# Expert loop of a routed feed-forward block: VectorE adds half a tile's answers ahead of that step's lower parts, and GpSimd sends each half on its own

## The chip, the cores and the metric

The kernel runs on one core of one Trainium2 chip. Its engines are TensorE (PE in the profile), VectorE (DVE), ScalarE (ACT), GpSimd (POOL) and SyncE (SP); each runs its own list of instructions in order, and they wait for one another through semaphores. The metric is the time of one execution on the device in microseconds; lower is better.

## The reference

An image batch `x` (4 x 256 x 64 x 64) goes through two layers. The first is a group norm and a 3 x 3 local attention, the second a windowed sum with learned gates and then a feed-forward block with eight experts, of which each of the 16384 tokens takes two. The change lies in that block. For a token `t` of 256 numbers it computes:

```python
logits = tokens.astype(jnp.float32) @ router_w.astype(jnp.float32).T
probs = jax.nn.softmax(logits, axis=-1)
rw, re = jax.lax.top_k(probs, TOP_K)
if TOP_K > 1:
    rw = rw / jnp.maximum(rw.sum(-1, keepdims=True), 1e-12)
...
for e in range(E):
    h = jax.nn.gelu(tokens @ w1[e] + b1[e], approximate=False)
    y = h @ w2[e] + b2[e]
    out = out + combine[:, e:e + 1] * y
```

with `w1[e]` and `w2[e]` of 256 x 256 and `combine` holding `rw` at the two chosen experts. All is float32.

## The kernel before

The kernel has three loops. The token loop (to about 900 us) computes everything up to the routing and writes each token's row, twice, to a buffer `sent` in HBM, sorted by expert. The **expert loop** (about 905 to 1417 us) runs over 71 tiles of 512 such rows, each tile with one expert, and sends every row's `y` to its place in the buffer `answers`. The output loop (to the end) fetches `answers`, combines and writes the result.

The expert loop is written once for each engine, and the order in which an engine's instructions stand in the code is the order in which it runs them. A step of the loop works on several tiles: `L` loads one (SyncE), `X` is the tile that is transposed, two tiles behind it stands `H`, the first product, and one tile behind that `Y`, the second product and the answers. A step is, engine by engine, in order:

- TensorE (`expert_loop_tensor`): `first` for the two halves of the hidden features of tile `H` (12 matmuls of 128 x 512, L1681), `turn` for tile `X` (8 transposes, L1666, into `xT_bank`), `second` for the two halves of the rows of tile `Y` (24 matmuls of 256 columns, L1698, into `y_bank[0]` and `y_bank[1]`). To keep float32's precision with a faster product, each operand is split into a high part and a lower part (the rest), and three products of the parts are summed. So `first` needs `xh` and `xl`, and `second` needs `hh` and `hl` of its tile, which were made one step earlier.
- ScalarE (`expert_loop_scalar`): copies of the next tile's weights `w1hs`, `w1ls`, `b1s`; Gelu of `h_bank` to `hid` (L1741, both halves; each waits for the `hl` of the tile before, which reads `hid`); `xh` (L1747, a copy of `xT_bank` to the high part); `hh` (L1752).
- VectorE (`expert_loop_vector`): `dest_i` (L1766, the rows' target numbers as integers, tile `Y`), `dest` (L1773, tile `X`), `xl` = `xT_bank` - `xh` for two halves (L1778), `hl` = `hid` - `hh` for two halves (L1783), a register load of the tile's expert number (L1609, `entry`), and `yy` = `y_bank` + `b2` for two halves (L1795).
- GpSimd (`expert_loop_gpsimd`): four indirect DMAs, one for each quarter of tile `Y` (128 rows of 1 KB), from `yy` to `answers` (L1648). Ahead of them it waits through the helper `alone` for `dest_int` (`dest_i` is there) and for `y_taken[0]` and `y_taken[1]` (both `yy` are there). `alone` is one `wait_ge` for each and then an increment of a semaphore on GpSimd itself.
- SyncE: the load `xin` of tile `L`, behind the transposes of the tile that used the buffer before.

`y_taken` is also what lets `second` write `y_bank` again. `yy` and `dest_i` have three buffers (`YB`), `xin` three, `xh`, `xl`, `hh`, `hl` two, `hid`, `xT_bank`, `h_bank` and `y_bank` one of each half. In the profile some buffers carry the name of a tensor whose space they share: `m_bank` is `xT_bank` or `h_bank`, `s_bank` is `y_bank`, `band` and `w_s` are the parts of `w2`, `b_all` holds the biases.

Of the kernel before, what the change touches and what calls it, by code (L numbers as in the profile page):

```python
# [88 lines left out]
def hybrid(nc, x, wqT, wkT, wvT, wo, bq, bk, bv, bo, wpT, bp, wg, rwT, w1, b1, w2, b2, out):  # L89
    f32 = mybir.dt.float32  # L90
# [4 lines left out]
    ALU = mybir.AluOpType  # L95
# [3 lines left out]
    P = 128  # L99
    NI, C, H, W = x.shape  # L100
    CC = C // P
# [4 lines left out]
    KT = BT // P  # L106
# [8 lines left out]
    E = rwT.shape[1]  # L115
# [13 lines left out]
    with ctx:  # L129
        def sb(name, shape, dt=f32):  # L130
            return ctx.enter_context(nc.sbuf_tensor(name, shape, dt))

        def sem(name):
            return ctx.enter_context(nc.semaphore(name))

        def sig(name, order):
            return Signal(sem(name), order)
# [50 lines left out]
        expert_i = sb("expert_i", [P, NJ], i32)  # L188
# [116 lines left out]
        def leave(eng, part):  # L305
            eng.sem_inc(left[part], 1)  # L306

        def enter(eng, part):
            eng.wait_ge(left[part], 5)
# [306 lines left out]
        def alone(eng, *waits):  # L616


            for s, v in waits:
                eng.wait_ge(s, v)  # L620
            eng.sem_inc(passed, 1)
# [16 lines left out]
        def column(ap, at):  # L638
            return ap[:, at:at + 1] if isinstance(at, int) else ap[:, bass.ds(at, 1)]
# [919 lines left out]
        b2_in = sem("b2_in")  # L1559
# [7 lines left out]
        def eb(name, shape, dt=f32):  # L1567
            return loop2.enter_context(nc.sbuf_tensor(name, shape, dt))

        b2_all = eb("b2_all", [P, E, C])  # L1570
        XIN = 3
        YB = 3
# [5 lines left out]
        hid = eb("hid", [P, CC, BT])  # L1578
        hh = eb("hh", [P, 2, CC, BT], f32r)
        hl = eb("hl", [P, 2, CC, BT], f32r)  # L1580
        yy = eb("yy", [P, YB, KT, C])
# [10 lines left out]
        hh_ready = [sig(f"hh_ready{i}", f"Hh{i}") for i in range(2)]  # L1592
        hl_ready = [sig(f"hl_ready{i}", f"Hl{i}") for i in range(2)]
        y_full = [sig(f"y_full{i}", f"Yf{i}") for i in range(2)]
        y_taken = [sig(f"y_taken{i}", f"Yt{i}") for i in range(2)]
        w_ready = sig("w_ready", "Hw")
        dest_ready = sig("dest_ready", "Xd")
        dest_int = sig("dest_int", "Yd")
        rows_in = [sem(f"rows_in{i}") for i in range(XIN)]
        rows_out = [sem(f"rows_out{i}") for i in range(YB)]  # L1600
        xT_bank, h_bank, y_bank = m_bank[0:2], m_bank[2:4], s_bank

        def tiles_loop(eng, n, body):
            for off in range(-3, n + 2):
                body(Iteration(None, off, n))

        def entry(eng, table, at, top):
            src = table[0:1, at:at + 1] if isinstance(at, int) else table[0:1, bass.ds(at, 1)]
            return eng.value_load(src, min_val=0, max_val=top)  # L1609
# [29 lines left out]
        def expert_loop_gpsimd(eng):  # L1639
            enter(eng, 1)  # L1640
            def body(it):
                if it.runs("Y"):

                    slot = it.block("Y") % YB
                    alone(eng, (dest_int.sem, dest_int.count(it, "Yd")),
                          *((y.sem, y.count(it, f"Yt{i}")) for i, y in enumerate(y_taken)))
                    for k in range(KT):
                        eng.indirect_dma_start(  # L1648
                            answers, bass.IndirectOffsetOnAxis(dest_i[:, slot, k:k + 1], 0),
                            yy[:, slot, k, :], None).then_inc(rows_out[slot], 16)  # L1650
            tiles_loop(eng, NJ, body)
            for i in range(YB):
                eng.wait_ge(rows_out[i], 16 * KT * ((NJ - i + YB - 1) // YB))
            leave(eng, 2)
# [102 lines left out]
        def expert_loop_vector(eng):  # L1757
            enter(eng, 1)
            def body(it):
                if it.runs("Y"):  # L1760

                    slot = it.block("Y") % YB
                    if it.block("Y") >= YB:
                        eng.wait_ge(rows_out[slot], it.block("Y") // YB * 16 * KT)
                    dest_ready.wait(eng, it.before().before().before(), "Xd")
                    eng.tensor_copy(dest_i[:, slot, :], dest[:, it.block("Y") % 4, :]).then_inc(dest_int.sem, 1)  # L1766
                if it.runs("X"):
                    par, at_ = it.parity("X"), it.block("X")
                    slot = at_ % XIN
                    eng.wait_ge(rows_in[slot], at_ // XIN * 16 + 16)  # L1770
                    dest_int.wait(eng, it.before(), "Yd")

                    eng.scalar_tensor_tensor(dest[:, at_ % 4, :], xin[:, slot, :, C + 1], column(expert_f, at_),  # L1773
                                             xin[:, slot, :, C], ALU.not_equal, ALU.add)\
                       .then_inc(dest_ready.sem, 1)
                    for c in range(CC):
                        xh_ready[c].wait(eng, it, f"Xh{c}")
                        eng.tensor_tensor(xl[:, par, c, :], xT_bank[c][:, :], xh[:, par, c, :].bitcast(f32),  # L1778
                                          ALU.subtract).then_inc(xl_ready[c].sem, 1)
                if it.runs("H"):  # L1780
                    for f in range(CC):
                        hh_ready[f].wait(eng, it, f"Hh{f}")
                        eng.tensor_tensor(hl[:, it.parity("H"), f, :], hid[:, f, :],  # L1783
                                          hh[:, it.parity("H"), f, :].bitcast(f32),
                                          ALU.subtract).then_inc(hl_ready[f].sem, 1)
                if it.runs("Y"):
                    slot = it.block("Y") % YB
                    e = entry(eng, expert_i, it.block("Y"), E - 1)
                    if it.block("Y") >= YB:
                        eng.wait_ge(rows_out[slot], it.block("Y") // YB * 16 * KT)  # L1790
                    if it.block("Y") == 0:
                        eng.wait_ge(b2_in, 16)
                    for half in range(2):
                        y_full[half].wait(eng, it, f"Yf{half}")
                        eng.tensor_tensor(yy[:, slot, 2 * half:2 * half + 2, :],  # L1795
                                          y_bank[half][:, :].rearrange("p (k c) -> p k c", k=2),
                                          b2_all[:, bass.ds(e, 1), :].broadcast_to([P, 2, C]),
                                          ALU.add).then_inc(y_taken[half].sem, 1)
            tiles_loop(eng, NJ, body)
            leave(eng, 2)  # L1800

# [169 lines left out]
```

## Time and profile before

| | us |
|---|---|
| three runs | 1598.2, 1592.33, 1595.22; median 1595.22 |
| the profiled execution | 1586.54 |
| its span, first to last instruction | 1584.8 |
| TensorE busy | 1306.3 (82%) |
| VectorE busy | 1067.5 (67%) |
| ScalarE busy | 993.9 (63%) |
| GpSimd busy | 685.3 (43%) |

The profile is of one execution. "Busy" is an engine's time in instructions that compute or, for GpSimd, that issue an indirect DMA. A row of a timeline has the start and the duration of an instruction (or of a few alike, one behind the other) in us from the span's start, the engine, the line, the operation, what is written and read, and in brackets how long the engine was idle before it and what is inferred to have ended that: "issue" when no wait of the profile explains it, "remote" when a signal of another engine came that the profile can't put to one instruction.

### The profile page before, as it was taken

The numbers are of one execution on the slowest core, as the hardware profiler recorded it, in microseconds if no ns is written. First come the engines' busy times: TensorE is split into PE (matmuls) and PEld (weight loads), VectorE is DVE, ScalarE is ACT, GpSimd is POOL, SyncE is SP. The second block draws the span as 40 slices with busy tenths as digits, with TensorE's granted clock in tenths as the row PEclk, the third lists the DMA queues.
The fourth block names the chain that finished last, engine by engine and source line by source line (L and its number), as shares of the span: only waits on it lengthen the run. The fifth ranks groups of instructions, "written<-read, shape, count | busy, mean of one in ns | idle before, by whom it ended". The sixth has DMA issues, their size and how long they took to land. (4 is left out here: it accounts for less than half of the span.)

```text
span 1584.8 us, 28465 instructions
## 1 busy us (share of the span) xinstructions
PE 1306.3 (82%) x8512; PEld 1134.9 (72%) x8512; DVE 1067.5 (67%) x3716; ACT 993.9 (63%) x2116; POOL 685.3 (43%) x770
## 2 busy tenths in 40 slices
PE   2999989899999999999985199999999999944333
PEld 2788778787787887888874188888888888833323
DVE  5487778787787777777776555655655555537765
ACT  2677778686777787787764276666666666622222
POOL 3115454544454453554434426655555565550000
PEclk7999999999999999999997599999999999985555
DMA  7524353535352222322212554444444444539998
GB/s 269 181 83 142 110 150 102 167 88 164 92 163 88 84 94 77 103 95 71 81 45 77 201 174 160 150 152 154 157 156 145 158 150 149 170 142 399 420 419 342
DMA packets 116678, 250.67 MB, mean 158 GB/s; under 512 B 39985, under 2 KB 53041, under 8 KB 112177
## 3 DMA queue, kind: packets, MB, share of 16 engines
q1 hardware_dynamic: 81776, 158.88, 30.7%
q0 software_dynamic: 25920, 71.08, 12.7%
q10 hardware_dynamic: 8832, 18.89, 3.1%
q8 instruction: 73, 1.20, 0.3%
q14 instruction: 77, 0.62, 0.1%
HBM read 136.27 MB, written 116.75 MB: 160 GB/s over the span
## 5 line engine op out<-in xcount | busy, mean ns | idle before, releaser
L1648 POOL DMA_INDIRECT answers<-yy,dest_i x284 | 285.9, 1007 | 232.5 <-DVE dest_i L1766 159.0
L1511 POOL DMA_INDIRECT sent<-tn,slot_s x256 | 275.5, 1076 | 214.2 <-DVE slot_s L1327 140.9
L1778 DVE TENSOR_TENSOR xl<-m_bank,xh 128x512 fp32r<-128x512 f32 x142 | 94.2, 688 | 146.1 <-issue 96.7
L1741 ACT ACTIVATE hid<-m_bank,b1s 128x512 f32<-128x512 f32 x142 | 93.8, 686 | 129.3 <-issue 91.4
L1698 PE MATMUL s_bank<-band,hh 128*128 x568 | 164.3, 289 | 5.3 <-DVE yy L1795 3.1
L776 PE MATMUL o_bank<-vv,at 128*128 128x256 f32 x512 | 140.9, 398 | 32.2 <-ACT at L964 15.9
L1698 PE MATMUL s_bank<-band,hl 128*128 x568 | 157.8, 278 | 1.0 <-issue 1.0
L1698 PE MATMUL s_bank<-w_s,hh 128*128 x568 | 157.9, 278 | 0.0
L1876 PE MATMUL m_bank<-ident,tot 128*128 128x128 f32 x256 | 62.2, 424 | 111.5 <-ACT fin L1890 82.2
L1503 POOL TENSOR_TENSOR rs<-ve,halves 128x4 f32<-128x4 f32 x64 | 64.8, 1019 | 198.1 <-DVE ve L1172 198.1
L744 PE MATMUL m_bank<-wvo,band 128*128 128x258 f32 x792 | 134.6, 306 | 13.1 <-DVE band L1312 10.7
L1876 PEld LDWEIGHTS m_bank<-ident,tot 128*128 128x128 f32 x256 | 50.2, 223 | 123.3 <-issue 97.4
L1795 DVE TENSOR_TENSOR yy<-s_bank,b_all 128x512 f32<-128x512 f32 x142 | 91.8, 685 | 64.1 <-remote 62.9
L744 PEld LDWEIGHTS m_bank<-wvo,band 128*128 128x128 f32 x792 | 108.8, 194 | 28.9 <-issue 27.2
L1890 ACT ACTIVATE fin<-m_bank 128x512 f32<-128x512 f32 x64 | 35.3, 595 | 145.1 <-DMA out_x<-fin 109.7
L744 PE MATMUL s_bank<-band,rT 128*128 128x256 f32 x768 | 124.4, 298 | 0.0
L776 PEld LDWEIGHTS o_bank<-vv,at 128*128 128x128 f32 x512 | 88.9, 192 | 47.0 <-ACT at L964 35.2
L1681 PE MATMUL m_bank<-xl,w1hs 128*128 128x512 f32 x284 | 112.0, 394 | 11.9 <-issue 11.8
L1681 PE MATMUL m_bank<-xh,w1ls 128*128 128x512 f32 x284 | 111.9, 394 | 4.0 <-issue 4.0
L1698 PEld LDWEIGHTS s_bank<-band,hh 128*128 128x128 f32 x568 | 106.7, 188 | 10.1 <-issue 9.9
L1681 PE MATMUL m_bank<-xh,w1hs 128*128 128x512 f32 x284 | 112.5, 396 | 0.7 <-issue 0.7
L1747 ACT ACTIVATE xh<-m_bank 128x512 fp32r<-128x512 f32 x142 | 80.2, 600 | 42.7 <-remote 33.0
(212 smaller groups left out, 3561.8 us busy)
## 6 DMA issues: line engine op xcount, KB each, us to landing
xin<-sent SPq DMA_DIRECT2D x71, 516.0 KB
got<-answers SPq DMA_DIRECT2D x32, 1024.0 KB, 8.2
xs<-in_x SPq DMA_DIRECT2D x32, 512.0 KB, 8.4
raw<-in_x SPq DMA_DIRECT2D x32, 512.0 KB
residual<-tt SPq DMA_DIRECT2D x32, 512.0 KB
res<-residual SPq DMA_DIRECT2D x32, 512.0 KB
out_x<-fin ACTq DMA_DIRECT2D x32, 512.0 KB, 8.8
answers<-yy,dest_i POOLq DMA_INDIRECT x284
```

What stands on the lines that cost most here:

```text
L744: last = eng.matmul(dst, lhs(i, c), rhs(j, c), start=(n == 0), stop=(n == len(passes) - 1))
L776: last = eng.matmul(o_bank[:, 0:C], at[:, k % 2, j, :], vv[:, value_slot(it.block("B"), k + j), 0:C], start=(j == 0), stop=(j == 1))
L1503: eng.tensor_tensor(rs[:, n, :], ve[:, n, :], halves[:, 0, 0:KT], ALU.pow).then_inc(root.sem, 1)
L1511: eng.indirect_dma_start(sent, bass.IndirectOffsetOnAxis(slot_s[:, par, j, k:k + 1], 0), tn[:, par, k, :], None).then_inc(scattered[par], 16)
L1648: eng.indirect_dma_start(answers, bass.IndirectOffsetOnAxis(dest_i[:, slot, k:k + 1], 0), yy[:, slot, k, :], None).then_inc(rows_out[slot] ...
L1681: last = eng.matmul(h_bank[f][:, :], w[:, par, c, fs], xx[:, par, c, :], start=(n == 0), stop=(n == 3 * CC - 1))
L1698: last = eng.matmul(y_bank[half][:, k * C:(k + 1) * C], hx[:, par, f, ts], rhs, start=(n == 0), stop=(n == 3 * CC - 1))
L1741: eng.activation(hid[:, f, :], h_bank[f][:, :], ACT.Gelu, bias=b1s[:, par, f:f + 1])\
L1747: eng.activation(xh[:, it.parity("X"), c, :], xT_bank[c][:, :], ACT.Copy)\
L1778: eng.tensor_tensor(xl[:, par, c, :], xT_bank[c][:, :], xh[:, par, c, :].bitcast(f32), ALU.subtract).then_inc(xl_ready[c].sem, 1)
L1795: eng.tensor_tensor(yy[:, slot, 2 * half:2 * half + 2, :], y_bank[half][:, :].rearrange("p (k c) -> p k c", k=2), b2_all[:, bass.ds(e, 1), ...
L1876: last = eng.transpose(m_bank[c][:, k * P:(k + 1) * P], tot[:, par, k, c * P:(c + 1) * P], ident[:, :])
```

## The change

VectorE's step is written in another order. The load of the expert number and `yy` of half 0 (`answer(0)`) come directly behind `xl`, then both `hl` (`lower`), then `yy` of half 1 (`answer(1)`). GpSimd waits for `dest_int` and for half 0, sends that half's two quarters, waits for half 1, and sends the other two. The waits on the semaphores and their counts are those of before, only placed elsewhere; the lists of TensorE, ScalarE and SyncE are the same.

```diff
@@ expert_loop_gpsimd
                     slot = it.block("Y") % YB
-                    alone(eng, (dest_int.sem, dest_int.count(it, "Yd")),
-                          *((y.sem, y.count(it, f"Yt{i}")) for i, y in enumerate(y_taken)))
                     for k in range(KT):
+                        half = k // 2
+                        if k == 0:
+                            alone(eng, (dest_int.sem, dest_int.count(it, "Yd")))
+                        if k % 2 == 0:
+                            alone(eng, (y_taken[half].sem, y_taken[half].count(it, f"Yt{half}")))
                         eng.indirect_dma_start(
@@ expert_loop_vector
+                if it.runs("Y"):
+                    e = entry(eng, expert_i, it.block("Y"), E - 1)
+                    answer(0)
                 if it.runs("H"):
...
+                    lower(0)
+                    lower(1)
                 if it.runs("Y"):
...
+                    answer(1)
             tiles_loop(eng, NJ, body)
```

VectorE, one step in the middle of the expert loop, before (`m_bank` is `xT_bank`, `s_bank` is `y_bank`, `b_all` the biases; the row "ISA" at L1795 is the wait for the buffer of `yy`):

```order
L1766 CAST dest_i<-dest 128x4 [waits dest_ready,rows_out0]
L1773 SCALAR_TENSOR_TENSOR dest<-xin,expert_f 128x4 [waits dest_int,rows_in0]
L1778 TENSOR_TENSOR xl<-m_bank,xh 128x512 [waits xh_ready0]
L1778 TENSOR_TENSOR xl<-m_bank,xh 128x512 [waits xh_ready1]
L1783 TENSOR_TENSOR hl<-hid,hh 128x512 [waits hh_ready0]
L1783 TENSOR_TENSOR hl<-hid,hh 128x512 [waits hh_ready1]
L1609 TENSOR_LOAD expert_i
L1609 ISA x2
L1795 ISA [waits y_full0,rows_out0]
L1795 TENSOR_TENSOR yy<-s_bank,b_all 128x512
L1795 TENSOR_TENSOR yy<-s_bank,b_all 128x512 [waits y_full1]
```

The same step of VectorE in the changed kernel:

```order
L1769 CAST dest_i<-dest 128x4 [waits dest_ready,rows_out0]
L1776 SCALAR_TENSOR_TENSOR dest<-xin,expert_f 128x4 [waits dest_int,rows_in0]
L1781 TENSOR_TENSOR xl<-m_bank,xh 128x512 [waits xh_ready0]
L1781 TENSOR_TENSOR xl<-m_bank,xh 128x512 [waits xh_ready1]
L1609 TENSOR_LOAD expert_i
L1609 ISA x2
L1797 ISA [waits y_full0,rows_out0]
L1797 TENSOR_TENSOR yy<-s_bank,b_all 128x512
L1785 TENSOR_TENSOR hl<-hid,hh 128x512 [waits hh_ready0]
L1785 TENSOR_TENSOR hl<-hid,hh 128x512 [waits hh_ready1]
L1797 TENSOR_TENSOR yy<-s_bank,b_all 128x512 [waits y_full1]
```

The two `hl` now stand between the two `yy`, and the register load behind `xl`.

GpSimd, two tiles in the middle of the loop, before:

```order
L1648 DMA answers<-yy,dest_i 48128x256 [waits y_taken1,dest_int,y_taken0]
L1648 DMA answers<-yy,dest_i 48128x256 x3
L1648 DMA answers<-yy,dest_i 48128x256 [waits y_taken1,dest_int,y_taken0]
L1648 DMA answers<-yy,dest_i 48128x256 x3
```

The same two tiles of GpSimd in the changed kernel:

```order
L1651 DMA answers<-yy,dest_i 48128x256 [waits dest_int,y_taken0]
L1651 DMA answers<-yy,dest_i 48128x256
L1651 DMA answers<-yy,dest_i 48128x256 [waits y_taken1]
L1651 DMA answers<-yy,dest_i 48128x256
L1651 DMA answers<-yy,dest_i 48128x256 [waits dest_int,y_taken0]
L1651 DMA answers<-yy,dest_i 48128x256
L1651 DMA answers<-yy,dest_i 48128x256 [waits y_taken1]
L1651 DMA answers<-yy,dest_i 48128x256
```

The wait for half 1 has moved from the first of a tile's sends to the third.

## Rows read from the trace of the kernel before

**Rows 1.** Costliest groups: line, engine, operation, count | busy, mean ns | idle, releaser.

```profile
L1795 DVE TENSOR_TENSOR yy<-s_bank,b_all 128x512 f32<-128x512 f32 x142 | 91.8, 685 | 64.1 <-remote 62.9
```

**Rows 2.** Table by stage, the expert loop's middle: busy us of each engine.

```profile
core 0: us, PE busy (x) PEld busy (x) DVE busy (x) ACT busy (x) POOL busy (x), PEclk, DMA share, GB/s
930.00:1390.00 460.00, 437.21 (x2928) 389.33 (x2927) 266.41 (x532) 301.98 (x598) 267.53 (x267) 1.00 0.47 154
```

**Rows 3.** Waits of 930 to 1390: who, for whom, us in total, times, longest.

```profile
POOL answers L1648 <- DVE dest_i L1766: 124.5, 52, 4.7
...
DVE yy L1795 <- remote: 57.1, 33, 3.3
```

**Rows 4.** Timeline of GpSimd, one cycle: start, us, operation, idle before.

```profile
1006.43 0.95 POOL L1648 DMA_INDIRECT answers<-yy,dest_i  x1 [3.35 <-DVE dest_i L1766]
1007.69 1.14 POOL L1648 DMA_INDIRECT answers<-yy,dest_i  x1 [0.30 <-issue]
...
1011.65 0.96 POOL L1648 DMA_INDIRECT answers<-yy,dest_i  x1 [0.30 <-issue]
...
1015.44 0.96 POOL L1648 DMA_INDIRECT answers<-yy,dest_i  x1 [0.30 <-issue]
1020.30 0.96 POOL L1648 DMA_INDIRECT answers<-yy,dest_i  x1 [3.91 <-DVE dest_i L1766]
```

**Rows 5.** Timeline of VectorE in the same cycle.

```profile
1007.32 1.28 DVE L1783 TENSOR_TENSOR hl<-hid,hh 128x512 fp32r<-128x512 f32 x2
...
1009.72 0.34 DVE L1766 CAST dest_i<-dest 128x4 int32<-128x4 f32 x1
...
1014.23 0.69 DVE L1778 TENSOR_TENSOR xl<-m_bank,xh 128x512 fp32r<-128x512 f32 x1 [0.75 <-issue]
1014.84 1.32 DVE L1783 TENSOR_TENSOR hl<-hid,hh 128x512 fp32r<-128x512 f32 x2
1018.12 1.29 DVE L1795 TENSOR_TENSOR yy<-s_bank,b_all 128x512 f32<-128x512 f32 x2 [1.96 <-remote]
```

**Rows 6.** Timeline of TensorE in the same cycle.

```profile
1010.87 1.03 PE L1666 MATMUL m_bank<-ident,xin 128*128 128x128 f32 x8
...
1014.45 0.28 PE L1698 MATMUL s_bank<-band,hl 128*128 x1
...
1019.19 0.37 PE L1698 MATMUL s_bank<-band,hh 128*128 x1
```

**Rows 7.** Timeline of ScalarE in the same cycle.

```profile
1013.60 0.60 ACT L1747 ACTIVATE xh<-m_bank 128x512 fp32r<-128x512 f32 x1 [0.84 <-remote]
...
1018.20 1.26 ACT L1741 ACTIVATE hid<-m_bank,b1s 128x512 f32<-128x512 f32 x2 [1.83 <-issue]
```

**Rows 8.** Timeline of GpSimd, an earlier cycle.

```profile
936.20 0.96 POOL L1648 DMA_INDIRECT answers<-yy,dest_i  x1 [2.48 <-DVE dest_i L1766]
...
945.22 0.96 POOL L1648 DMA_INDIRECT answers<-yy,dest_i  x1 [0.30 <-issue]
950.89 0.95 POOL L1648 DMA_INDIRECT answers<-yy,dest_i  x1 [4.71 <-DVE dest_i L1766]
```

**Rows 9.** Timeline of TensorE in that earlier cycle.

```profile
941.13 1.03 PE L1666 MATMUL m_bank<-ident,xin 128*128 128x128 f32 x8
```

**Rows 10.** Timeline of ScalarE in that earlier cycle.

```profile
946.23 0.60 ACT L1747 ACTIVATE xh<-m_bank 128x512 fp32r<-128x512 f32 x1 [0.85 <-remote]
```

**Rows 11.** Timeline of VectorE in that earlier cycle.

```profile
946.86 0.69 DVE L1778 TENSOR_TENSOR xl<-m_bank,xh 128x512 fp32r<-128x512 f32 x1 [0.76 <-issue]
...
948.72 1.29 DVE L1795 TENSOR_TENSOR yy<-s_bank,b_all 128x512 f32<-128x512 f32 x2
```

**Rows 12.** Timeline of GpSimd, a later stretch.

```profile
1117.41 0.96 POOL L1648 DMA_INDIRECT answers<-yy,dest_i  x1 [3.91 <-DVE dest_i L1766]
...
1129.87 0.96 POOL L1648 DMA_INDIRECT answers<-yy,dest_i  x1 [1.28 <-DVE dest_i L1766]
...
1143.85 0.96 POOL L1648 DMA_INDIRECT answers<-yy,dest_i  x1 [3.63 <-DVE dest_i L1766]
```

**Rows 13.** Line 1609 (the expert number), 1000 to 1020: VectorE's sequencer, ns.

```profile
L1609 DVEq TENSOR_LOAD <-expert_i x3: 300/304/315, 1001.4 to 1015.3; - x3
```

More of the change, by code:

```diff
@@ L1779, in body @@
                                           ALU.subtract).then_inc(xl_ready[c].sem, 1)
-                if it.runs("H"):
[L1781 to L1785, printed above, removed]
-                if it.runs("Y"):
[L1787 to L1798, printed above, removed]
@@ new lines, in lower, with answer @@
+                def lower(f):
+                    hh_ready[f].wait(eng, it, f"Hh{f}")
+                    eng.tensor_tensor(hl[:, it.parity("H"), f, :], hid[:, f, :],
+                                      hh[:, it.parity("H"), f, :].bitcast(f32),
+                                      ALU.subtract).then_inc(hl_ready[f].sem, 1)
+                def answer(half):
+                    slot = it.block("Y") % YB
+                    if half == 0:
+                        if it.block("Y") >= YB:
+                            eng.wait_ge(rows_out[slot], it.block("Y") // YB * 16 * KT)
+                        if it.block("Y") == 0:
+                            eng.wait_ge(b2_in, 16)
+                    y_full[half].wait(eng, it, f"Yf{half}")
+                    eng.tensor_tensor(yy[:, slot, 2 * half:2 * half + 2, :],
+                                      y_bank[half][:, :].rearrange("p (k c) -> p k c", k=2),
+                                      b2_all[:, bass.ds(e, 1), :].broadcast_to([P, 2, C]),
+                                      ALU.add).then_inc(y_taken[half].sem, 1)
```

## The prediction

> **What bounds the kernel now.** I read the page's costliest groups first, then the table by stage, the waits of the expert loop, and last the timelines of GpSimd, VectorE, ScalarE and TensorE over one stretch of it. The change touches the expert loop alone, so the stage is 930 to 1390 us. There TensorE is busy 437 of 460 us at the full granted clock, VectorE 266 and GpSimd 268 [rows 2]: TensorE is nearly full, and a gain can come only out of its 23 idle us and of the matmuls that run late. The waits name two things: VectorE's add `yy` (the answers) waits 33 times, 57.1 us in all, for "remote", and GpSimd's sends wait 124.5 us [rows 3]. That second wait is put down to the cast `dest_i`, but the cast ran at 1009.72, some 10 us ahead of the sends at 1020.30; of the three signals that a tile's sends wait for, the last is the second `yy` [rows 4, 5].
>
> The timelines show the pattern. GpSimd sends eight quarter tiles without a pause, the fifth (the first of the next tile, at 1011.65) after the same 0.30 us gap as the others, and then sits idle for 3.91 us: from 1006.43 to 1020.30, one cycle of two tiles takes 13.87 us [rows 4]. (1390 - 930) / 13.87 gives 33 cycles, as many as `yy` has waits. In the middle of the pause `yy` starts, at 1018.12 [rows 5], although TensorE's last matmul for it began at 1014.45 and took 0.28 [rows 6]: it was ready 3.4 us earlier. The last send began at 1015.44 [rows 4]. I read it thus, and it is an inference from these times: **signals of TensorE that fall into the later part of a run of sends arrive only after the run's end**, here 2.68 us after the last send's start. I call this moment the release R. The next run starts 2.18 us after R: 1.29 for the two `yy` [rows 5] and 0.89 from their end to the send at 1020.30. The loop closes: 9.01 (first to last send) + 2.68 + 2.18 = 13.87.
>
> Signals from the earlier part of a run are not held as long. The transposes begun at 1010.87 end at 1011.90, which is run + 5.47 [rows 4, 6], and the copy `xh` of their second half starts at 1013.60, run + 7.17, after 0.84 us of "remote" and well ahead of R [rows 7].
>
> **The change, part by part.**
>
> *The first half's add comes first, and its sends need not wait for the second.* At R VectorE adds half 0 first, as before, but GpSimd may send on it alone. One `yy` is 0.685 [rows 1], so the first send moves from R + 2.18 to R + 0.685 + 0.89 = R + 1.57: 0.61 earlier, and with 33 cycles **-20 us**. Before, the lower parts `hl` stand ahead of `yy`, but they ran at 1014.84, under the wait [rows 5], so moving them saves nothing by itself.
>
> *The lower parts now stand behind it.* Two `hl` take 1.28 to 1.32 [rows 5], and TensorE's second product of the next step waits for both. Before, they were done by R, and that product started at 1019.19, R + 1.07 [rows 6]. Now they end at about R + 0.685 + 1.3 = R + 2.0. TensorE is 0.9 us later against R, and as the sends start 0.61 earlier, **1.5 us later against the run of sends**. ScalarE's next Gelu waits for `hl` too, since it overwrites `hid`: in the trace it starts at 1018.20, R + 0.08 [rows 7], now at about R + 1.4.
>
> *What that shift costs.* The trace holds one run with such a shift, only smaller. In the run that starts at 936.20 the transposes began at 941.13 and ended 1.03 later, at run + 5.96 [rows 8, 9]: 0.5 us later than in the run above. Yet the second `xh` started at 946.23, run + 10.03 instead of + 7.17 [rows 10], its `xl` at 946.86, `yy` at 948.72 [rows 11], and GpSimd's idle time was 4.71 instead of 3.91 [rows 8]: +0.80 in that cycle. Under a shift of 1.5 us the transposes end at about run + 7, inside the held part. Then `xh` (0.60 [rows 10]) and `xl` (0.69 [rows 11]) of each half that was held come behind R and ahead of `yy` in VectorE's order. If half 1 alone is held: 0.60 + 0.69 = 1.29, less the 0.61, +0.68 a cycle, +22 us. If both are: 2 x 0.60 + 0.69 = 1.89, less 0.61, +1.28, +42 us. If the Gelu ahead of them on ScalarE is held as well, some 0.65 more (two take 1.26 [rows 7]): +1.93, +64 us. I take the middle of the first two, +0.98 a cycle, **+32 us**: it is near the one measured run, which with a third of the shift already stood at +0.80.
>
> *Small terms.* The register load of the tile's expert number, which stood between `hl` and `yy`, now stands between `xl` and `yy`: 0.30 for the load [rows 13] and some more for the steps behind it. While `yy` waits for R it costs nothing, and beside the 0.69 of `xl` on the engine little; I take 0, and at most 0.5 x 33 = 17 us where nothing covers it, which would only lengthen a slower case. Could it be a gain? No, since nothing is taken away. GpSimd's extra waits (three in place of one) cost nothing by the rows: the fifth send, behind such a wait, has the same 0.30 gap [rows 4]. Behind GpSimd's new wait for half 1 only that half's two sends are queued; behind VectorE's wait for half 0 now stand `hl` too, and so the second product and the Gelu. SyncE's loads of rows wait for the transposes and shift with them. At the ends of the loop single steps of this size move, 1 us either way. The other loops are untouched.
>
> A send beside `hl` can be longer: at 1007.69 it took 1.14, beside `hl` at 1007.32, where others take 0.96; at 1015.44, beside `hl` at 1014.84, it stayed 0.96 [rows 4, 5]. The Trainium skill, page "SBUF — State Buffer", section "SBUF: two separate sides", says that VectorE with two SBUF inputs and a GpSimd operation that reads SBUF take one shared port pair under an exclusive lock, and whoever comes second waits for the whole instruction. The trace agrees in part, with 0.18 us. By that rule the change, which puts `hl` under the first sends of a run, would add about 0.2 x 33 = 6 us; the sum above stands without it.
>
> **Rivals.**
>
> *The shift is harmless.* If the second `xl` still starts ahead of R, the -0.61 stands alone, the cycle is 13.26, and the time is 1595 - 20 = 1575. For it: in the usual run `xl` starts at 1014.23, 3.9 us ahead of R [rows 5], and the shift is 1.5. Against it: the run from 936.20, where 0.5 us moved `xl` by 2.9. This is the case that turns the sign, and it decides from the point at which the second `xl` starts sooner than the last send's start + 2.68. Chance 0.15.
>
> *The runs break up.* With half 1 behind `hl`, GpSimd may pause after two sends, and TensorE's signals get through in the pauses. The trace shows one stretch of broken runs: the 16 sends from 1117.41 on have pauses of up to 1.28 among them, and the next begins at 1143.85 [rows 12]: four tiles in 26.44, 6.61 a tile against 6.93. Over 66 tiles that is -21 us, and -10 if it holds for half of them: 1574 to 1585. Against it: in the sum half 1's `yy` ends at R + 2.6, ahead of the third send at R + 1.57 + 2 x 1.26 = R + 4.1. Chance 0.13.
>
> *Gain and delay cancel.* One half's `xh` and `xl` held by only half their length cost the 0.61 that the early send gains: 1595. So it would also be if the sends come no earlier (the change not doing what it says) because SyncE or the next add sets the pace. Chance 0.14.
>
> **How the numbers follow.** The profiled execution took 1586.54 us (its span 1584.8), 8.7 below the median of 1595.22. The sum gives 1586.5 + 32 = 1618.5 on it, and 1627 on the median; all times of the cases are on the median. About 0.5% (8 us) is what a measurement of this kernel can tell from no change. The forecast (+22 to +64) has 0.58, the rivals 0.15, 0.13 and 0.14. The forecast's own range is 1617 to 1659. The range for 8 in 10 reaches from 1576, which takes in the broken runs and the edge of the harmless shift, to 1650, which leaves out the case in which the Gelu is held in every cycle. Faster by over 0.5%: 0.28, within: 0.14, slower: 0.58.
>
> **What would show it.** Right: runs of eight sends stay, with the first send some 1.6 us after the start of half 0's `yy`; the second product starts right behind the second `hl`; the second `xl` starts later than the last send + 2.68; cycles are near 14.8 us. Wrong: cycles near 13.3 with `xl` done while `yy` still waits (first rival), or pauses among the eight sends and 6.4 to 6.6 us a tile (second). The reading of held signals itself falls if, in the later part of a run of sends, TensorE's signals are acted on without delay.

## The result, and the profile after

The changed kernel takes 1612.15 us (median of 10 runs, 1605.43 to 1621.72), the kernel before beside it 1594.97 (10 runs): a ratio of 1.0108, 95% interval 1.0084 to 1.0131. It is **17 us slower**. The forecast was slower, at 1627 with a range of 1576 to 1650: the sign came as forecast, and the forecast amount (+32) was nearly twice the measured one. The result lies below the forecast's own range, 1617 to 1659; the wider range holds it because that range took in the rivals.

The profiled execution took 1611.2 us, 24.7 more than that of before. Not all of this is the change's. The first matmul of the expert loop starts at 921.14, against 914.01 before, behind code that is the same in both; the first load of the output loop starts at 1442.52 against 1417.79. So the expert loop takes 521.4 instead of 503.8 us: +17.6, as much as the medians differ.

The page's costliest groups and the table by stage for the changed kernel (columns as in [rows 1] and [rows 2]; the loads' timeline is SyncE's):

```profile
L1651 POOL DMA_INDIRECT answers<-yy,dest_i x284 | 287.0, 1011 | 249.4 <-DVE yy L1797 173.3
L1701 PE MATMUL s_bank<-band,hh 128*128 x568 | 164.7, 290 | 29.7 <-DVE hl L1785 22.8
L1797 DVE TENSOR_TENSOR yy<-s_bank,b_all 128x512 f32<-128x512 f32 x142 | 97.7, 688 | 33.2 <-remote 23.0
```

```profile
930.00:1390.00 460.00, 426.87 (x2811) 375.75 (x2811) 259.31 (x512) 290.92 (x576) 256.02 (x253) 1.00 0.46 147
```

```profile
1442.52 1.27 SPq L1843 DMA_DIRECT2D got<-answers  x3
```

TensorE is busy 427 of the 460 us instead of 437. `yy` waits less than before (33.2 us against 64.1 in [rows 1]), and yet GpSimd waits for `yy`: it is no longer the signal from TensorE that comes last, but work that now stands ahead of `yy`. And the second product has a wait that was not there before, 22.8 us for `hl`.

One cycle of two tiles shows what stands there. GpSimd in the changed kernel, the cycle that answers to [rows 4]:

```profile
1007.44 1.24 POOL L1651 DMA_INDIRECT answers<-yy,dest_i  x1 [4.28 <-DVE yy L1797]
...
1011.51 1.06 POOL L1651 DMA_INDIRECT answers<-yy,dest_i  x1 [0.30 <-DVE yy L1797]
...
1016.67 0.96 POOL L1651 DMA_INDIRECT answers<-yy,dest_i  x1 [0.30 <-issue]
1021.87 1.24 POOL L1651 DMA_INDIRECT answers<-yy,dest_i  x1 [4.25 <-DVE yy L1797]
```

VectorE in it, and then ScalarE (compare [rows 5] and [rows 7]):

```profile
1018.14 0.69 DVE L1781 TENSOR_TENSOR xl<-m_bank,xh 128x512 fp32r<-128x512 f32 x1 [4.93 <-issue]
1019.55 0.69 DVE L1781 TENSOR_TENSOR xl<-m_bank,xh 128x512 fp32r<-128x512 f32 x1 [0.73 <-ACT xh L1750]
1020.39 0.69 DVE L1797 TENSOR_TENSOR yy<-s_bank,b_all 128x512 f32<-128x512 f32 x1
1020.99 1.28 DVE L1785 TENSOR_TENSOR hl<-hid,hh 128x512 fp32r<-128x512 f32 x2
```

```profile
1016.06 0.69 ACT L1744 ACTIVATE hid<-m_bank,b1s 128x512 f32<-128x512 f32 x1 [2.09 <-remote]
1017.51 0.60 ACT L1750 ACTIVATE xh<-m_bank 128x512 fp32r<-128x512 f32 x1 [0.76 <-remote]
1018.92 0.60 ACT L1750 ACTIVATE xh<-m_bank 128x512 fp32r<-128x512 f32 x1 [0.82 <-remote]
```

And TensorE (compare [rows 6]):

```profile
1013.74 1.03 PE L1669 MATMUL m_bank<-ident,xin 128*128 128x128 f32 x8
...
1022.48 0.38 PE L1701 MATMUL s_bank<-band,hh 128*128 x1 [1.16 <-DVE hl L1785]
```

The transposes end at 1013.74 + 1.03 = 1014.77, 7.33 us after the run's start. Their two halves reach ScalarE at 1017.51 and 1018.92, the second `xl` runs until 1020.24, and only then does `yy` start. TensorE's second product starts 0.21 behind the end of the second `hl`. The cycle takes 1021.87 - 1007.44 = 14.43 us.

### The profile page after: what moved, and what is told of

Read it like the earlier page. It is cut to its first block and busy times, and to the rows that moved or that the text cites. A ratio compares the mean times of both kernels' runs of the same rounds, so it can differ in the third digit from the quotient of the medians.

```text
span 1609.4 us, 28536 instructions
## 1 busy us (share of the span) xinstructions
PE 1325.7 (82%) x8512; PEld 1145.9 (71%) x8512; DVE 1069.2 (66%) x3716; ACT 993.3 (62%) x2116; POOL 687.6 (43%) x770
## 5 line engine op out<-in xcount | busy, mean ns | idle before, releaser
L1701 PE MATMUL s_bank<-band,hh 128*128 x568 | 164.7, 290 | 29.7 <-DVE hl L1785 22.8
L776 PE MATMUL o_bank<-vv,at 128*128 128x256 f32 x512 | 146.7, 411 | 23.1 <-ACT at L964 12.9
L1797 DVE TENSOR_TENSOR yy<-s_bank,b_all 128x512 f32<-128x512 f32 x142 | 97.7, 688 | 33.2 <-remote 23.0
L1701 PEld LDWEIGHTS s_bank<-w_s,hh 128*128 128x128 f32 x568 | 106.8, 188 | 3.1 <-issue 2.9
```

What stands on the lines that cost most here:

```text
L776: last = eng.matmul(o_bank[:, 0:C], at[:, k % 2, j, :], vv[:, value_slot(it.block("B"), k + j), 0:C], start=(j == 0), stop=(j == 1))
L1701: last = eng.matmul(y_bank[half][:, k * C:(k + 1) * C], hx[:, par, f, ts], rhs, start=(n == 0), stop=(n == 3 * CC - 1))
L1797: eng.tensor_tensor(yy[:, slot, 2 * half:2 * half + 2, :], y_bank[half][:, :].rearrange("p (k c) -> p k c", k=2), b2_all[:, bass.ds(e, 1), ...
```

## The experiments

The runs below were taken in four groups, on three chips; there the kernel before itself takes 1627.69 to 1632.03 us. In a profile of the kernel before taken in one of the groups (`before_again`), the first matmul of the expert loop starts at 941.84 instead of 914.01, and a step takes 7.06 instead of 6.94. So times are compared within a group only. For the expert loop I use the **mean step**: the start of the first matmul of `first` in step 65 less that in step 5, over 60. A step is one tile, so a cycle of two tiles is two steps.

| kernel | us | before beside it | ratio, 95% interval | steps 5 and 65 start at | mean step |
|---|---|---|---|---|---|
| before (first profile) | 1586.54 | | | 952.59, 1368.76 | 6.94 |
| changed (first profile) | 1611.2 | | | 959.53, 1393.33 | 7.23 |
| `before_again` | 1624.1 | 1627.69 | single run | 981.40, 1404.70 | 7.06 |
| `after_again` | 1652.72 | 1627.69 | 1.0131, 1.0093 to 1.0169 | 997.29, 1442.64 | 7.42 |
| `half_sends` | 1676.95 | 1632.03 | 1.0291, 1.0269 to 1.0312 | 974.18, 1448.71 | 7.91 |
| `vector_order` | 1663.82 | 1632.03 | 1.0202, 1.0182 to 1.0223 | 985.89, 1442.31 | 7.61 |
| `no_sends_before` | 1584.21 | 1632.03 | single run | 980.13, 1363.07 | 6.38 |
| `no_sends_after` | 1581.96 | 1632.03 | single run | 978.62, 1361.55 | 6.38 |
| `plain_sends` | 1578.38 | 1627.69 | single run | 987.25, 1370.18 | 6.38 |
| `drain_lag` | 1683.78 | 1627.69 | 1.0329, 1.0296 to 1.0362 | 985.66, 1444.62 | 7.65 |
| `answers_first` | 1639.8 | 1629.79 | 1.0068, 1.0037 to 1.0099 | 988.64, 1423.40 | 7.25 |
| `pause_lag` | 1589.36 | 1629.79 | 0.9740, 0.9699 to 0.9781 | 987.01, 1369.94 | 6.38 |
| `lag_only` | 1633.97 | 1630.25 | 1.0031, 0.9999 to 1.0062 | 990.73, 1415.45 | 7.08 |
| `pause_only` | 1586.28 | 1630.25 | 0.9749, 0.9706 to 0.9792 | 980.87, 1366.55 | 6.43 |

### The two kernels again

> The kernel before, unchanged, for a profile on the chip of this group. Held signals: cycles of two tiles with eight sends, as in the first profile; if the chip is slower, either the token loop is longer or the cycle is.

> The changed kernel, unchanged, timed on the chip of this group beside the kernel before. Held signals: a cycle 0.6 us longer than before's, +17 to +20 us. Rival, the slow-down belongs to one chip: no difference here.

The slow-down comes again where the kernel before itself takes 2% longer: +1.3%, 25 us, where 17 to 20 had been expected. Per cycle the step table gives 2 x (7.42 - 7.06) = 0.7 us, against 2 x (7.23 - 6.94) = 0.6 in the first pair.

### Is it the sends at all?

In both kernels the indirect DMA is replaced by a count on the semaphore, and the output loop reads the residual twice instead of the answers (the lines of the output loop are left out here):

```diff
-                        eng.indirect_dma_start(
-                            answers, bass.IndirectOffsetOnAxis(dest_i[:, slot, k:k + 1], 0),
-                            yy[:, slot, k, :], None).then_inc(rows_out[slot], 16)
+                        eng.sem_inc(rows_out[slot], 16)
```

> The kernel before without the sends of answers (GpSimd only counts the semaphore up; the output loop reads the residual in place of the answers). Held signals: no yy waits for remote, no pattern of two steps, every step at TensorE's 6.4 us, the loop some 0.5 x 70 = 35 us shorter. Rival, the waits come from something else on TensorE or the loads: steps stay at 6.9.

> The changed kernel without the sends of answers, in the same way. Held signals: as without sends before, 6.4 us a step within 0.1. Rival, direct chain: TensorE's second product waits for hl behind yy in every step, so steps are longer than without sends before, by 0.3 us or more.

Without the sends both orders take the same 6.38 us a step. The groups of VectorE in 960 to 1380, of `no_sends_before` and then of `no_sends_after`, have no "remote" ahead of `yy` any more:

```profile
L1793 DVE TENSOR_TENSOR yy<-s_bank,b_all 128x512 f32<-128x512 f32 x132 | 84.5, 680 | 0.6 <-issue 0.6
```

```profile
L1795 DVE TENSOR_TENSOR yy<-s_bank,b_all 128x512 f32<-128x512 f32 x132 | 90.7, 687 | 1.8 <-issue 0.4
```

This settles two things. The waits of `yy` come from the sends, and the new order by itself, with `hl` behind `yy`, costs TensorE nothing: what it costs appears only together with the sends. (`yy` also waits for its buffer, that is for earlier sends to have landed. That is not the wait: the cast `dest_i` of the same tile waits for the same count, and it ran at 1009.72, 8.4 us ahead of `yy` [rows 5].)

### Which property of the sends?

The same bytes, from the same buffer and on GpSimd's queue, but as plain DMAs to rows in order (so the answers land in other places):

```diff
-                        eng.indirect_dma_start(
-                            answers, bass.IndirectOffsetOnAxis(dest_i[:, slot, k:k + 1], 0),
-                            yy[:, slot, k, :], None).then_inc(rows_out[slot], 16)
+                        row = (it.block("Y") * KT + k) * P
+                        eng.dma_start(answers[row:row + P, :], yy[:, slot, k, :]).then_inc(rows_out[slot], 16)
```

> The kernel before with plain DMAs in place of the indirect ones: the same 128 rows of 1 KB, on GpSimd's queue, but to rows in order (the answers land in the wrong places). If the hold comes from GpSimd's making of the indirect DMAs: no remote waits of yy, steps of 6.4 us, 25 us faster or more. If it comes from the DMA traffic itself: the waits stay, steps near 6.9.

Steps fall to 6.38 us although the transfers stay: the table by stage has a DMA share of 0.51. GpSimd's group and the stage's row (960 to 1380) of `plain_sends`:

```profile
L1649 POOL DMA_DIRECT2D answers<-yy x263 | 140.9, 542 | 305.1 <-DVE dest_i L1765 299.3 <-issue 5.7
```

```profile
960.00:1380.00 420.00, 420.00 (x2896) 384.18 (x2895) 257.53 (x528) 297.92 (x594) 140.55 (x263) 1.00 0.51 168
```

A plain send holds GpSimd for 0.54 us, an indirect one for 1.01. So it is not the amount of traffic. What is left is the indirect sends themselves: GpSimd's work on them, by its kind or its length, or the scattered rows that they write. This run does not tell these apart, since all three changed; the pauses below leave the rows scattered and still reach 6.38 and 6.43 us a step.

### The two parts of the change

`half_sends` has the changed GpSimd code with VectorE's old order:

```diff
-                    alone(eng, (dest_int.sem, dest_int.count(it, "Yd")),
-                          *((y.sem, y.count(it, f"Yt{i}")) for i, y in enumerate(y_taken)))
...
+                        if k % 2 == 0:
+                            alone(eng, (y_taken[half].sem, y_taken[half].count(it, f"Yt{half}")))
```

`vector_order` has VectorE's new order (this part of the change's diff) with GpSimd's old wait for both halves:

```diff
+                    answer(0)
...
+                    lower(0)
+                    lower(1)
...
+                    answer(1)
```

> GpSimd sends each half as soon as it is there; VectorE keeps the order of before (both lower parts hl, then both yy). Held signals (the theory): from the release R on the first send comes 0.6 us sooner, and TensorE is as early as before, so it is 0.6 us later against the run of sends; the one run of before with such a shift lost 0.8. So +0.2 us a cycle of two tiles, 0 to +10 us in all. Rival, the shift is harmless: -0.6 a cycle, -20 us. Rival, only the order on VectorE matters: 0.

> VectorE in the changed order (yy of half 0, both hl, yy of half 1); GpSimd waits for both halves as before. Held signals: yy of half 1 comes behind hl, so the first send of a run moves from R + 2.18 to R + 0.69 + 1.3 + 0.69 + 0.89 = R + 3.55; TensorE is 0.9 later against R but 0.45 earlier against the run, so xl is done ahead of R; +1.37 a cycle, some +45 us. Rival, what costs is the direct chain (TensorE's second product waits for hl whatever the sends do): as much as the whole change, +17 us.

Each part alone is worse than both together. `vector_order` came out the way that was worked out, with a smaller amount: +2.0%, 32 us, where some 45 had been expected. In its trace the first send at 1030.04 comes 3.38 us after `yy` starts (3.55 expected), and `xl` is done long before:

```profile
1021.09 1.29 DVE L1778 TENSOR_TENSOR xl<-m_bank,xh 128x512 fp32r<-128x512 f32 x2 [2.47 <-ACT xh L1747]
1026.66 0.69 DVE L1794 TENSOR_TENSOR yy<-s_bank,b_all 128x512 f32<-128x512 f32 x1 [4.29 <-remote]
```

`half_sends` missed my number by far: 45 us slower (1676.95 - 1632.03), not 0 to 10. VectorE and GpSimd in its trace:

```profile
1038.50 1.29 DVE L1781 TENSOR_TENSOR xl<-m_bank,xh 128x512 fp32r<-128x512 f32 x2 [5.55 <-ACT xh L1750]
1039.71 1.28 DVE L1786 TENSOR_TENSOR hl<-hid,hh 128x512 fp32r<-128x512 f32 x2
1040.91 1.28 DVE L1798 TENSOR_TENSOR yy<-s_bank,b_all 128x512 f32<-128x512 f32 x2
```

```profile
1026.28 0.96 POOL L1651 DMA_INDIRECT answers<-yy,dest_i  x1 [2.77 <-DVE yy L1798]
...
1035.37 0.96 POOL L1651 DMA_INDIRECT answers<-yy,dest_i  x1 [0.30 <-issue]
1042.38 0.96 POOL L1651 DMA_INDIRECT answers<-yy,dest_i  x1 [6.05 <-DVE yy L1798]
```

Here both `xl` and both `hl` stand behind the release and ahead of `yy`: the next run starts 7.01 us after the last send, where before it took 4.86 (1020.30 - 1015.44, [rows 4]). I had taken the +0.80 of the one run of before as the whole price of such a shift, but that was a single cycle after which the kernel returned to its usual rhythm. When sends come early in every cycle, the shift seems to renew itself; this is a reading, and no run varies the shift alone. It goes so far that TensorE itself stops within the run (its timeline in `half_sends`):

```profile
1034.00 0.28 PE L1701 MATMUL s_bank<-w_s,hh 128*128 x1
1034.97 0.28 PE L1701 MATMUL s_bank<-band,hl 128*128 x1 [0.70 <-issue]
...
1036.39 0.28 PE L1701 MATMUL s_bank<-band,hl 128*128 x1 [0.89 <-issue]
...
1037.83 0.37 PE L1701 MATMUL s_bank<-band,hl 128*128 x1 [0.93 <-issue]
1038.00 0.63 PE L1684 MATMUL m_bank<-xh,w1hs 128*128 128x512 f32 x1
```

The last of these lines shows a second cost. After these stops, in which TensorE was busy 1.49 of the 4.00 us from 1034 to 1038, the next matmuls take 0.63 instead of 0.39. The granted clock (third from the end of the stage's row) is 0.51 from 1038 to 1041, TensorE's lower level, 1.2 GHz, and 1.00 again from 1041 to 1045:

```profile
1038.00:1041.00 3.00, 3.00 (x9) 2.33 (x9) 2.50 (x5) 3.00 (x7) 0.00 (x0) 0.51 0.50 176
```

Over 960 to 1380 it is 0.96 on average in `half_sends` and 1.00 in the changed kernel. So a part of the 45 us may be the clock; no run separates it.

So the order on VectorE, which looks like the costly part, repairs most of what the half sends break: with both, `hl` stands behind the first `yy` and so off that chain, and the slow-down goes from 2.9% to 1.1 to 1.3%.

### Taking `xl` off the chain

The changed kernel with `xl` behind the second `yy`:

```diff
-                    for c in range(CC):
-                        xh_ready[c].wait(eng, it, f"Xh{c}")
-                        eng.tensor_tensor(xl[:, par, c, :], xT_bank[c][:, :], xh[:, par, c, :].bitcast(f32),
-                                          ALU.subtract).then_inc(xl_ready[c].sem, 1)
...
                 if it.runs("Y"):
                     answer(1)
+                if it.runs("X"):
+                    par = it.parity("X")
+                    for c in range(CC):
+                        xh_ready[c].wait(eng, it, f"Xh{c}")
+                        eng.tensor_tensor(xl[:, par, c, :], xT_bank[c][:, :], xh[:, par, c, :].bitcast(f32),
+                                          ALU.subtract).then_inc(xl_ready[c].sem, 1)
```

> The changed kernel with VectorE's xl moved behind its yy of half 1 (order: yy half 0, both hl, yy half 1, both xl). If what costs is that late transposes bring xh and xl behind the release and ahead of yy, then yy no longer waits for xl: yy starts some 1.3 us sooner after the release, but both hl still wait for hh behind the late xh on ScalarE, so TensorE's second product comes only 0.4 us sooner. A cycle 0.4 to 1.3 us shorter than the changed kernel's: between 6 us slower and 23 us faster than before. Rival, xl is not what yy waits for: as the changed kernel, +1.1 to +1.3%.

It gives back less than half: 7.25 us a step against 7.42, still 0.7% slower than before. The measured 10 us of loss lie outside the span that I gave (6 slower to 23 faster). GpSimd now sends four at a time and waits for each tile's `yy`, which waits for TensorE in every step:

```profile
1067.37 0.69 DVE L1793 TENSOR_TENSOR yy<-s_bank,b_all 128x512 f32<-128x512 f32 x1 [2.80 <-PE s_bank L1701]
...
1074.88 0.69 DVE L1793 TENSOR_TENSOR yy<-s_bank,b_all 128x512 f32<-128x512 f32 x1 [3.55 <-PE s_bank L1701]
```

The rhythm changed from eight sends to four, so this run says that `xl` was in the chain, but not cleanly how much of the 0.6 us a cycle it carried.

### Breaking the runs of sends

If long runs of indirect sends hold TensorE's signals, pauses must cure it. First attempt: GpSimd waits, ahead of each tile, until the previous tile's sends have landed, and the first tile waits for the second tile's answers, so that sends run a tile behind.

```diff
+                    if it.block("Y") > 0:
+                        last = it.block("Y") - 1
+                        alone(eng, (rows_out[last % YB], (last // YB + 1) * 16 * KT))
+                    else:
+                        alone(eng, *((y.sem, y.count(it.after(), f"Yt{i}")) for i, y in enumerate(y_taken)))
```

> The order of before on VectorE and one wait for both halves on GpSimd; but GpSimd also waits, ahead of each tile's sends, until the sends of the tile before have landed, and the first tile's sends wait for the second tile's answers, so that sends run about one tile behind. Held signals: runs of four with a pause of some 1.3 us, in which TensorE's signals come through; steps near TensorE's 6.4 us, 25 to 40 us faster than before. Rival, no gain from pauses (the hold is not tied to the length of a run): the pauses only delay the sends, 7.0 us a step or more, slower than before.

3.3% slower. The wait for landing is too long (most pauses are 2.4 to 3.3 us, 1.3 had been expected), and the lag fills the three buffers, so VectorE waits for the sends (waits of `drain_lag`, 960 to 1390):

```profile
DVE dest_i L1771 <- DMA answers<-yy,dest_i: 197.4, 53, 5.1
...
DVE yy L1800 <- remote: 1.2, 1, 1.2
```

By its time alone this run would speak for the rival, that pauses only delay the sends. But `yy` waits for a held signal once in the whole stretch: the hold is gone, and what costs is the new wait.

Second attempt, with a pause of a fixed length: four buffers (`YB = 4`), and a fill of an unused tile (`pad`, 128 x 1152) ahead of each tile's sends but the first's, with the lag (`pause_lag`), without it (`pause_only`), and the lag without the fill (`lag_only`). The diff is that of `pause_only`; `lag_only` has the four buffers and the first tile's wait of the diff above, and `pause_lag` both:

```diff
-        YB = 3
+        YB = 4
...
+                    if it.block("Y") > 0:
+                        if it.block("Y") > 1:
+                            eng.wait_ge(padded, it.block("Y") - 1)
+                        eng.memset(pad[:, :], 0.0).then_inc(padded, 1)
                     alone(eng, (dest_int.sem, dest_int.count(it, "Yd")),
```

> The kernel before, but GpSimd sends about one tile behind (the first tile's sends wait for the second tile's answers; yy and dest_i get a fourth buffer) and fills an unused tile ahead of each further tile's sends, about 1 us, so that no run is longer than four sends. Held signals: TensorE's signals come through in each pause, none is waited for by the next sends, steps of 6.4 to 6.6 us, 20 to 35 us faster than before. Rival, a pause of 1 us is too short or the lag is lost: pattern of two steps as before, 0 to +20 us.

> As the kernel with lag and pause, without the lag: the fill of some 1 us ahead of each tile's sends, four buffers. Held signals: the fill keeps runs at four sends, but each tile's sends wait for the second yy of their own tile; if TensorE's signal for it comes in the pause, the loop falls into step by itself at 6.4 to 6.6 us, as fast as with the lag; if that signal is held until behind the run, 7.3 us a step, as the first run of four in the kernel before (7.31), some 25 us slower than before. Rival, the pause does nothing: 6.9 us a step, as before.

> As the kernel with lag and pause, without the pause: only the first tile's sends wait for the second tile's answers, and yy and dest_i have four buffers. Held signals in long runs: GpSimd sends without a pause, so TensorE's signals are held, the lag is used up within some tiles, and the pattern of two steps comes back: within 0.5% of before. Rival, the lag (or the fourth buffer) is what gained: 2 to 2.6% faster.

The fill gains 2.5 to 2.6% with or without the lag; lag and fourth buffer without the fill gain nothing. With the lag it is 40 us, more than the 20 to 35 that I had given. GpSimd and the stage's row (960 to 1380) of `pause_only`:

```profile
1157.41 0.96 POOL L1654 DMA_INDIRECT answers<-yy,dest_i  x1 [0.30 <-issue]
1158.37 1.09 POOL L1650 MEMSET pad<- 128x1152 f32 x1
1159.62 0.97 POOL L1654 DMA_INDIRECT answers<-yy,dest_i  x1 [0.16 <-issue]
```

```profile
960.00:1380.00 420.00, 419.07 (x2880) 382.47 (x2880) 274.33 (x525) 293.47 (x590) 331.44 (x325) 1.00 0.52 167
```

Beside the fourth buffer, which gained nothing in `lag_only`, the only thing added is work, 1.09 us of it a tile on an engine that the kernel waits for, and TensorE is busy 419 of 420 us. Between two tiles' sends there are now 1.25 us in place of 0.30. Whether it is the gap that helps or the kind of work in it, no run separates, and other lengths were not tried. This version takes 1586.28 us where the kernel before takes 1630.25: it beats both kernels.

## Why the prediction was right or wrong

**What bounds the kernel: right.** The wait of `yy` for signals of TensorE that the sends hold back was inferred from times. The sends left out and plain sends each remove it, and steps fall to 6.38 us. The pause also brings 6.4 us, but by another way: the waits do not vanish. In `pause_lag` (960 to 1380) `yy` waits about as much in all as in [rows 3], in more and shorter pieces, and TensorE is busy throughout:

```profile
DVE yy L1803 <- remote: 56.9, 77, 1.2
```

So held signals need not cost anything, as long as none is late enough to stop TensorE. That they arrive only behind the run, at one moment, did not hold (below). How the hold works inside the chip stays open.

**The first send comes earlier: right.** 0.61 was expected. The first send follows the start of `yy` half 0 by 1.48 (1021.87 - 1020.39) instead of 2.18 for the pair before; 1.57 had been worked out.

**TensorE is later against the run: right.** The transposes end at run + 7.33 ("about run + 7"), and the second product starts behind the second `hl`, as said. Most runs still have eight sends.

**What the shift costs: the term that was mis-sized.** I took the middle between one held half (+0.68 a cycle) and two (+1.28), +0.98, and so cycles of 14.85. The cycle shown takes 14.43, +0.56. Its parts: from the last send to `yy` 3.72 instead of 2.68 (+1.04), from there to the first send 1.48 instead of 2.18 (-0.70), the run itself 9.23 instead of 9.01 (+0.22). The step that failed is the assumption that held signals arrive at one moment, the release. Here they come one by one: ScalarE's Gelu of half 1 starts at 1016.06, 0.61 ahead of the last send, `xh` of half 0 at 1017.51, 1.45 later, and `xh` of half 1 at 1018.92, another 1.41 later. So half 0's `xh` and `xl` are done under the wait, and only half 1's delay `yy`: the lower of my two ends. The Gelu is held too (2.09 of "remote"), which the sum had kept for its dearest case, but ScalarE is idle for another 0.76 behind it, so it costs nothing here. The register load, which the sum put at 0, may be the 0.15 between the end of the second `xl` (1020.24) and `yy`. With 33 cycles, 0.56 is 18 us, as measured in the loop (+17.6).

**The other profile of the changed kernel shows another case.** In `after_again` the pauses look like this (GpSimd, then ScalarE):

```profile
1230.34 1.24 POOL L1651 DMA_INDIRECT answers<-yy,dest_i  x1 [4.87 <-DVE yy L1797]
...
1239.57 0.96 POOL L1651 DMA_INDIRECT answers<-yy,dest_i  x1 [0.30 <-issue]
1245.40 1.24 POOL L1651 DMA_INDIRECT answers<-yy,dest_i  x1 [4.88 <-DVE yy L1797]
```

```profile
1237.72 0.69 ACT L1744 ACTIVATE hid<-m_bank,b1s 128x512 f32<-128x512 f32 x1 [3.06 <-remote]
1239.13 0.69 ACT L1744 ACTIVATE hid<-m_bank,b1s 128x512 f32<-128x512 f32 x1 [0.72 <-remote]
1241.97 1.09 ACT L1750 ACTIVATE xh<-m_bank 128x512 fp32r<-128x512 f32 x2 [2.15 <-remote]
```

Both halves' `xh` run one behind the other from 1241.97 on, 2.40 after the last send, and both stand ahead of `yy`, which starts at 1243.92. This cycle takes 1245.40 - 1230.34 = 15.06 us, against 1246.37 - 1232.35 = 14.02 in `before_again`: +1.04. So it is in 21 of the 23 long pauses from 960 to 1390, while in the first profile (930 to 1390) the halves come one by one in 18 of 27. (The mean step shows less than +1.04 a cycle, as shorter runs of sends stand between.) That +1.04 is near the +0.98 that I had taken is luck: I had averaged two cases, and each profile shows mostly one of them. Why the two profiles differ stays open.

**Sends beside `hl`.** In each run now two sends are longer, 1.24 and 1.06 instead of 0.96, which makes the +0.22 (the run of before had one of 1.14). The prediction had named about 0.2 us a cycle, from that row, and left it out of the sum. It is tied to `hl`: from 960 to 1390 in the changed kernel, 57 of the 90 sends that overlap an `hl` take over 1.0 us, and none of the other 147. The Trainium skill, page "SBUF — State Buffer", section "SBUF: two separate sides", says that of a VectorE operation with two SBUF inputs and a GpSimd operation that reads SBUF the one that starts first has the shared port pair for the whole instruction, and the other fully blocks. The trace agrees that sends are slowed there, by 0.28 and 0.10 us in this run; the send at 1011.51 began 0.83 us before the end of its pair of `hl` and lost only 0.10.

**The rivals.** The harmless shift fell: the second `xl` starts at 1019.55, 2.88 after the last send, past the point named (2.68). Broken runs came in a few places only and did not set the time. Gain and delay do not cancel: the interval of the ratio, 1.0084 to 1.0131, excludes it. A rival that I had not listed, that the second product's wait for `hl` (22.8 us in the page) is a loss that the order brings by itself, fell with `no_sends_after`: the same order costs nothing when `yy` is not late.

## What to carry to other kernels

When one consumer's wait ends long after its producer's work, look for what the chip does at the moment when the waits end, not only for who is named; in the kernel before, `yy` started 2.4 to 3.0 us behind the start of a run's last indirect DMA in nearly all of the loop's long pauses. A change that lets such a run start sooner moves everything else later against it, and may lose more than the head start. An engine that is waited for can be made to do more work and the kernel gets faster, if the work breaks up what disturbs the bounding engine: test a fixed pause before reordering. And read more than one cycle, and more than one profile, before giving a term its size: here two profiles of one kernel differ in which signals are late.

## What the hardware showed that I had not expected

- TensorE's signals are not all held until the end of a run but can come through slowly within it: the two halves of the transposes reach ScalarE 1.41 us apart in the changed kernel's first profile, 1.44 (1012.16 and 1013.60) in the kernel before. In `half_sends` TensorE itself stops in beats of 1.4 us (1034.97, 1036.39, 1037.83).
- It is TensorE's signals that are late, not every engine's. In the same run of sends VectorE starts the second `xl` 0.03 us behind the end of ScalarE's `xh` (1013.60 + 0.60, then 1014.23 [rows 5, 7]).
- Short stops of TensorE can cost a second time: after the stops in `half_sends` its granted clock was 0.51 for about 3 us.
- A plain DMA of 128 rows on the same queue holds GpSimd for 0.54 us and delays no `yy` that the trace shows (`plain_sends`); an indirect one takes 1.01. Beside VectorE's `hl` an indirect one takes up to 1.24 in the cycle shown.
- A pause of 1.25 us, filled with work, after four indirect sends keeps TensorE busy 419 of 420 us; gaps of 0.30 do not.
- The same kernel can differ by 2% between places: the kernel before takes 1595 us in the first comparison and 1628 to 1632 on the three chips of the experiments. Between its two profiles (1586.54 and 1624.1), 28 of the 38 us lie ahead of the expert loop (941.84 against 914.01). What makes the difference is not shown.
